# Attention and score products of TensorE in one group, and both output copies ahead of the queries on ScalarE

**Profile.** How to read it: one execution, slowest core, us unless ns; L and a number is a source line. 1 busy time by engine, 2 the same in 40 slices (tenths; PEclk the granted TensorE clock), 3 DMA queues, 4 the chain that set the end, 5 groups by cost and what they waited for, 6 DMA issues and landing times.

```text
span 710.0 us, 37903 instructions; the slowest of 8 cores (705.0 to 710.0 us)
## 1 busy us (share of the span) xinstructions
PE 688.8 (97%) x15440; PEld 601.9 (85%) x15440; DVE 650.1 (92%) x1352; ACT 644.4 (91%) x1442; POOL 572.9 (81%) x642
## 2 busy tenths in 40 slices
PE   5799999999999999999999999999999999999996
PEld 4688888888888888888888888888888888888884
DVE  4699999999999999999999999999999999999995
ACT  1599999999999999999999999999999999999994
POOL 2588898888987979888888888888898888889771
PEclk9899999999999999999999999999999999999998
DMA  8310220111111111111011011000000000011111
GB/s 227 108 33 3 51 61 15 39 50 38 44 50 38 38 51 43 38 51 49 28 55 50 27 50 54 27 15 26 27 15 26 27 14 27 26 37 37 43 43 47
DMA packets 22319, 30.67 MB, mean 43 GB/s; under 512 B 4823, under 2 KB 21000, under 8 KB 22152
## 3 DMA queue, kind: packets, MB, share of 16 engines
q1 hardware_dynamic: 21032, 27.85, 12.9%
q10 hardware_dynamic: 1120, 0.40, 0.3%
HBM read 15.36 MB, written 12.85 MB: 40 GB/s over the span
## 4 chain that ended last, share of the span: by engine, by line
PE 77%; DVE 12%; issue 3%; POOL 3%; DMA 2%; ACT 2%; ACTq 1%; SPq 0%
PE low_banks L804 13%; PE low_banks L778 12%; PE low_banks L790 12%; PE o_banks L820 11%; PE q_bank L832 10%; PE q_bank L766 5%; POOL probs L473 3%; PE q_bank L769 3%; DVE sums L702 3%; PE q_bank L767 3%; PE k_bank L767 2%; PE k_bank L766 2%; PE k_bank L769 2%; DVE neg_max L663 2%; DVE logits L671 2%
## 5 line engine op out<-in xcount | busy, mean ns | idle before, releaser
L473 POOL TENSOR_TENSOR probs<-probs,inv_sums 128x392 f32<-128x392 f32 x256 | 212.7, 852 | 104.7 <-DVE inv_sums L710 104.7
L702 DVE TENSOR_REDUCE sums<-probs 128x8 f32<-128x392 f32 x256 | 136.5, 533 | 18.3 <-ACT probs L515 13.9
L671 DVE TENSOR_TENSOR logits<-low_banks,neg_max 128x392 f32<-128x392 f32 x256 | 132.9, 561 | 4.4
L790 PE MATMUL low_banks<-ident,probs 113*113 113x113 f32 x1024 | 129.8, 266 | 4.0 <-POOL probs L473 2.6
L790 PEld LDWEIGHTS low_banks<-ident,probs 113*113 113x113 f32 x1024 | 123.4, 179 | 10.2 <-POOL probs L473 5.9
L515 ACT ACTIVATE probs<-logits 128x392 f32<-128x392 f32 x256 | 124.5, 546 | 3.2 <-DVE logits L671 2.6
L463 POOL TENSOR_TENSOR xn_lo<-xn,xn_hi 128x392 fp32r<-128x392 f32 x128 | 121.1, 946 | 5.7 <-ACT xn_hi L548 5.7
L663 DVE TENSOR_REDUCE neg_max<-low_banks 128x16 f32<-128x784 f32 x128 | 123.2, 962 | 1.5
L523 ACT COPY probs_t<-low_banks 128x392 f32<-128x392 f32 x256 | 112.3, 485 | 5.4 <-PE low_banks L790 4.9
L778 PE MATMUL low_banks<-k_pair,q_t 64*49 64x98 f32 x4096 | 115.3, 250 | 0.7 <-ACT k_pair L528 0.5
L346 POOL TENSOR_SCALAR xn<-x1r,cur_mean_B,cur_rstd_B 128x392 f32<-128x392 f32 x64 | 109.3, 1708 | 1.3 <-issue 1.3
(11 more groups left out here) (95 smaller groups left out, 1213.7 us busy)
## 6 DMA issues: line engine op xcount, KB each, us to landing
out<-y_t SPq DMA_DIRECT2D x64, 196.0 KB, 3.6
xr<-in_x SPq DMA_DIRECT2D x56, 206.5 KB, 3.5
xr<-in_x SPq DMA_DIRECT2D x8, 295.0 KB, 3.8
bias_tab<-in_bias_rev SPq DMA_DIRECT2D x49, 0.8 KB
mask_tab<-in_mask SPq DMA_DIRECT2D x1, 392.0 KB, 8.4
w_qkv_B<-in_qkv_w_B SPq DMA_DIRECT2D x1, 192.0 KB, 6.9
w_qkv_A<-in_qkv_w_A ACTq DMA_DIRECT2D x1, 192.0 KB, 6.1
group_avg<-in_group ACTq DMA_DIRECT2D x1, 64.0 KB, 3.9
```

Of the source, the lines that this page charges most:

```text
L473: nc.gpsimd.tensor_tensor(heads, heads, inv, ALU.mult).then_inc(probs_done, 1)
L671: nc.vector.tensor_tensor(logits[:, half], pair_scores(half).rearrange("p (j h k) -> p j h k", h=2, k=N), top, ALU.add).then_inc(shifted, 1)
L702: nc.vector.tensor_reduce(sums[:, 2 * half:2 * half + 2, :].rearrange("p h j -> p (h j)"), heads_of(st, half).rearrange("p h j k -> p (h j ...
L790: last = nc.tensor.transpose(pt_banks[0:PAIR_ROWS, half, b * 128:b * 128 + PAIR_ROWS], probs[st.n % 2][0:PAIR_ROWS, 2 * half + h, 2 * pp:2 ...
```

**Timings so far.**

| what | us |
|---|---|
| time, median of 3 (lowest to highest) | 713.02 (712.72 to 714.25) |
| the profiled execution's own time | 711.8 |
| its span on the slowest core | 710.0 (the cores: 705.0 to 710.0) |
| PE (TensorE matmul) busy | 688.8 (97%) |
| PEld (TensorE weight load, overlaps PE) busy | 601.9 (85%) |
| DVE (VectorE) busy | 650.1 (92%) |
| ACT (ScalarE) busy | 644.4 (91%) |
| POOL (GpSimd) busy | 572.9 (81%) |
| granted TensorE clock, mean, per core | 0.983 to 0.994 of full speed |

**Reference program.**

```python
def _attn(x, qkv_w, qkv_b, proj_w, proj_b):          # both layers, cut
    xw = window_partition(x)                          # (windows, N=49, 128)
    qkv = (xw @ qkv_w + qkv_b).reshape(-1, N, 3, 4, 32)
    q, k, v = qkv[:, :, 0], qkv[:, :, 1], qkv[:, :, 2]
    attn = einsum('wnhd,wmhd->whnm', q, k) * scale    # A: + mask, B: + rel_bias
    attn = softmax(attn, axis=-1)
    out = einsum('whnm,wmhd->wnhd', attn, v).reshape(-1, N, 128)
    return window_reverse(out @ proj_w + proj_b)

x = x + shifted_attn(_gn(x), ...)   # layer A, x is (64, 56, 56, 128) f32
x = x + attn_with_bias(_gn(x), ...) # layer B
```

**Patch.** TensorE: `attend(prev)` and `scores()` become one group, `attend_and_score(prev, nxt)`. For each of 4 window pairs it goes through the 4 quarters of the array, issues one score product and then the two attention products of another quarter, and it waits for the inputs of both at its start. ScalarE: the copy of the second half of the attention outputs, `take_outputs(., 1)`, moves from the end of the step in which the products were made to the next step, behind `high_part(after)` and ahead of `take_outputs(., 0)` and `copy_queries(nxt)`.

```diff
--- before.py
+++ after.py
@@ -566,6 +566,7 @@
                 if after is not None:
                     high_part(after)
                 if before is not None:
+                    take_outputs(before, 1)
                     take_outputs(before, 0)
                 if nxt is not None:
                     if nxt.stream == "B" and nxt.strip == 0:
@@ -583,8 +584,6 @@
                 at_phase(cur, (MEAN, VAR), stat_copy(act), order="BA")
                 if nxt is not None:
                     copy_values(nxt)
-                if prev is not None:
-                    take_outputs(prev, 1)
             walk(step)
 
 
@@ -768,18 +767,50 @@
                 at_least(pe, lo_done, st.n + 1)
                 return nc.tensor.matmul(bank[:, 0:TOK], w_high[:, cols], xn_lo[st.n % 2][:, :], start=False, stop=True)
 
-            def scores():
-
-                wins = {place(win): win for win in range(WINS)}
-                for j in range(PAIRS):
-                    for half, hp in ((0, 0), (1, 1), (0, 1), (1, 0)):
-                        win = wins[j, half]
-                        channels = slice(2 * hp * HD, (2 * hp + 2) * HD)
-                        last = nc.tensor.matmul(
-                            score_banks[half * WPAD:half * WPAD + N, hp, j * 2 * N:(j + 1) * 2 * N],
-                            q_t[channels, win * N:(win + 1) * N],
-                            k_pair[channels, win].rearrange("p h k -> p (h k)"), start=True, stop=True)
-                last.then_inc(scores_done, 1)
+            CORNERS = ((0, 0), (1, 1), (0, 1), (1, 0))
+
+            def score(pair, corner):
+
+                half, hp = CORNERS[corner % 4]
+                win = {place(w): w for w in range(WINS)}[pair, half]
+                channels = slice(2 * hp * HD, (2 * hp + 2) * HD)
+                return nc.tensor.matmul(
+                    score_banks[half * WPAD:half * WPAD + N, hp, pair * 2 * N:(pair + 1) * 2 * N],
+                    q_t[channels, win * N:(win + 1) * N],
+                    k_pair[channels, win].rearrange("p h k -> p (h k)"), start=True, stop=True)
+
+            def attend(st, block, corner):
+
+                half, a = CORNERS[corner % 4]
+                keys = slice(a * WPAD, a * WPAD + N)
+                for h in (2 * half, 2 * half + 1):
+                    channels = slice(h * HD, (h + 1) * HD)
+                    last = nc.tensor.matmul(
+                        o_banks[channels, a, block * N:(block + 1) * N], v_sb[st.n % 3][keys, block, channels],
+                        probs_t[keys, h // 2, h % 2, block // 2, block % 2, :], start=True, stop=True)
+                return last
+
+            def attend_and_score(prev, nxt):
+
+                if prev is not None:
+                    at_least(pe, v_copied, prev.n + 1)
+                    at_least(pe, pt_copied, 2 * prev.n + 2)
+                    at_least(pe, o_copied, 2 * prev.n)
+                if nxt is not None:
+                    at_least(pe, shifted, 2 * nxt.n)
+                    at_least(pe, q_copied, nxt.n + 1)
+                    at_least(pe, k_copied, 2 * nxt.n + 2)
+                for pair in range(PAIRS):
+                    for corner in range(4):
+                        last = pair == PAIRS - 1 and corner == 3
+                        if nxt is not None:
+                            scored = score(pair, corner)
+                            if last:
+                                scored.then_inc(scores_done, 1)
+                        if prev is not None:
+                            attended = attend(prev, pair, corner + 2)
+                            if last:
+                                attended.then_inc(o_done, 1)
 
             def transpose_probs(st, half):
 
@@ -805,22 +836,6 @@
                                             tokens[:, b * 2 * WPAD:(b + 1) * 2 * WPAD],
                                             w[:, 2 * CH:3 * CH], start=True, stop=True)
                 last.then_inc(v_done, 1)
-
-            def attend(st):
-
-
-                at_least(pe, v_copied, st.n + 1)
-                at_least(pe, pt_copied, 2 * st.n + 2)
-                at_least(pe, o_copied, 2 * st.n)
-                for block in range(PAIRS):
-                    for a in range(2):
-                        keys = slice(a * WPAD, a * WPAD + N)
-                        for h in range(HEADS):
-                            channels = slice(h * HD, (h + 1) * HD)
-                            last = nc.tensor.matmul(
-                                o_banks[channels, a, block * N:(block + 1) * N], v_sb[st.n % 3][keys, block, channels],
-                                probs_t[keys, h // 2, h % 2, block // 2, block % 2, :], start=True, stop=True)
-                last.then_inc(o_done, 1)
 
             def project_outputs(st, nxt):
 
@@ -855,14 +870,7 @@
                 if nxt is not None:
                     values(nxt, prev)
                 group_averages(pe, cur, prev)
-                if prev is not None:
-                    attend(prev)
-                if nxt is not None:
-                    at_least(pe, shifted, 2 * nxt.n)
-                    at_least(pe, q_copied, nxt.n + 1)
-                    at_least(pe, k_copied, 2 * nxt.n + 2)
-                if nxt is not None:
-                    scores()
+                attend_and_score(prev, nxt)
             walk(step)
 
 
```

**Predicted.** The prediction took TensorE to bound the kernel where the change acts. Of 0.35 us less per step it expected 0.15 to show, over 128 steps 19 us: 713 - 19 = 694 us, 8 times in 10 between 682 and 722.

**Outcome.** Run time went up by 187.8%.

The changed kernel takes 2051.83 us (median of 4, 2050.41 to 2051.94) against 712.87 before: a ratio of 2.8775, 95% interval 2.8724 to 2.8826. It is 1,339 us slower, or 10.5 us for each of the 128 steps. Left out from here on are executions in which the cores of one die showed a lower granted clock than the others and took longer (the kernel before once took 770.3 us, with one die at 0.87 to 0.89).

What follows compares the result with a forecast made beforehand.

Steps and rivals of the forecast that it cites:

- strongest way to slower: Array can't hold 64x64 and 64x32 products at once and drains at each shape change; about 1,065 us; slower overall 0.30.
- TensorE bounds the kernel: Where the change acts, TensorE is busy 82.80 of 83.00 us; attention 0.74 and score products 0.82 us of each step.
- It lets score products run beside attention products: In the merged group, four quarters work at once: 1.02 us of passes each, about 1.2 us with overhead, 0.35 less.
- the sign: In the trace before, first full product after the scores takes 0.38 us, the next 0.18; a change may cost 0.1.
- Only part of the gain shows: Per step, ScalarE has 0.26 us idle before it is full; 0.15 us expected for each of 128 steps, 19 us.
- The merged group waits for the shifted logits: At the merged group's start: logits ready just 0.08 us before attention starts now, 374.79 against 374.87.
- The moved output copy only rearranges: On ScalarE: moving an output copy only rearranges its work; no size given.
- The price of the slower way: In each step, 31 added shape changes at 0.1 us or more give 3.1 us, less 0.35; about 1,065 us.

**Why the prediction was wrong.**

The prediction gave 694 us, in a range of 682 to 722, and named the right mechanism only as its strongest way to slower, at 1,065 us. The main cause of the measured 2,051.8 us is that TensorE doesn't run 64x64 score products and 64x32 attention products side by side: at each change of shape it lets the products before run out first, and 31 such changes stand in each group. With the score products cut to 32 queries, so that all products are 64x32 (17 of the 49 query rows are then left out), the same instructions in the same order took 698.4 us; with the attention products widened to 64 channels, so that all are 64x64 (half the outputs are then of the wrong head), 752.0 us; with the weaving undone, 726.2 us.

- **TensorE bounds the kernel, and the two groups of 1.56 us are on its path.** Right: woven in runs of four score products and eight attention products, the group took 2.27 us, 0.71 more, which is 91 us over 128 steps, and the kernel took 88 us more. In the changed kernel the chain of waits is 98% TensorE.
- **"It lets score products run beside attention products", with 1.02 us of passes in a quarter and about 1.2 us in all.** This is the step that failed. It took the four quarters as free for any product. Its sum also gives no reason for a gain: 1.02 us is what the passes of the two separate groups fill already, so the 0.35 us could only come out of the other 0.54 us. With one shape some of that does go: with score products of 32 queries the woven group took 1.26 us. With two shapes a turn of one score and two attention products took 0.505 us at the full clock, 8.1 us for the 16 turns. The trace of before had the sign: the first full product after the scores took 0.38 us and the next 0.18.
- **Only part of the gain shows, 0.15 of 0.35 us a step, as ScalarE fills up.** The share came out near, the reason isn't shown. With score products of 32 queries the group was 0.30 us shorter, 38 us over 128 steps, and the kernel 14 us faster than before (19 of 45 us had been expected), with ScalarE busy for 79.7 of 83 us. But TensorE's idle time grew by 18 us, and by 17 in the kernel without the weaving, so the next point can account for most of what is missing.
- **The merged group waits for the shifted logits, ready 0.08 us ahead of it.** It was named and given no term of its own. With the weaving undone and this wait at the head kept, the kernel was 13 us slower than before, with 17 us more of TensorE's idle time; at one step shown, TensorE stood idle for 0.75 us ahead of attention products that don't read the logits.
- **The moved output copy only rearranges.** Right: with that copy alone moved, the kernel gave a ratio of 1.0001 (0.9987 to 1.0016).
- **The price of the slower way, 0.1 us for each change of shape, 1,065 us.** The mechanism was right and the sum lacked two terms. (It also counted 31 added changes; the group of before had one already, so 30 are added.) By estimates from eight passes of 128 columns in 0.89 us, a score product streams for 0.17 us and two heads side by side for 0.086. So 0.26 of the 0.505 us of a turn is streaming; the other 0.25 is two changes, 0.12 us each. The 32 changes give 4.0 us a step, near the price named. But products of the same step then no longer share the array, 16 x 0.26 = 4.1 us of streaming in place of 1.56, which adds 2.5. Together 6.5 us a step, 830 us, would give about 1,545. The rest, 4.0 us a step or some 510 us, is an estimate by difference and goes with the granted clock, which fell from 0.99 to 0.68. Rows of one step agree: from 1017.25 to 1023.42 us the work outside the group took 6.17 us, against 3.63 before (5.19 - 1.56), and the group behind it, up to 1032.65, took 9.23 us, against 8.1 at the full clock. That is 3.7 us in all. No run held the clock while it kept the 31 changes, and why the clock fell stays open.

The Trainium skill, page "TensorEngine Tiling (Array Packing)", section "Key Properties", states that changing the tiling mode, and not only the tile, drains TensorE. By that rule every one of the 31 changes between 64x64 and 64x32 is a drain, and the trace agrees: a score product alone, between two changes, takes 0.30 us, of which 0.17 are its passes by the estimate above.

The chances, 0.62 for faster and 0.30 for slower, were too kind for a gain that hung on one property of the array that had not been tested, and the range left out the case it had priced at 1,065 us.

**What to carry to other kernels.**

Before weaving small TensorE products, look at the shape of array piece that each takes, and weave only those of one shape. Padding to get there can cost more than it brings: with all products 64x64 the woven kernel took 752 us against 713 for two plain groups, and the 698 us with 64x32 leave query rows out. Keep products of different shapes in long runs: 1 change of shape in a group went with 713 us, 7 with 801, 15 with 1,049 and 31 with 2,052. When two groups are merged, let each product wait for its own inputs; one wait for both at the head went with 13 us here. When a rival mechanism has a sign in the trace, price all that follows from it: the stall, the parallel work that is lost, and the clock.

**What the runs showed of the hardware.**

- A run of score products between two changes of shape costs nearly the same with one to four of them in different quarters: 0.30 us for one, 0.30 for two in diagonal quarters, 0.32 for four. All 16 in one run took 0.82.
- Weight loads didn't run ahead across a change: in the changed kernel they stop, as from 1007.29 to 1007.43 us, until the first product of the other shape starts.
- The granted clock fell inside the woven groups, though TensorE had a product under way all the time. Windows of the changed kernel, in order, with the clock in the third column from the end:

```profile
999.89:1006.20 6.31, 6.31 (x25) 5.54 (x26) 4.22 (x8) 4.43 (x9) 0.00 (x0) 0.55 0.00 0
1006.20:1008.71 2.51, 2.51 (x31) 1.51 (x32) 0.79 (x3) 1.00 (x2) 2.27 (x3) 1.00 0.03 7
1008.71:1017.25 8.54, 8.54 (x68) 4.57 (x67) 0.26 (x1) 0.00 (x0) 1.98 (x2) 0.51 0.00 0
1017.25:1023.42 6.17, 6.17 (x26) 5.40 (x26) 4.11 (x7) 4.43 (x9) 0.00 (x0) 0.57 0.00 0
```

  The clock rises towards the end of a stretch of full-size products (first and last window) and falls within the woven group behind it. It stays low into the next step, so full-size products pay too: a pass of a query product takes 0.33 us in place of 0.18. With 15 changes in a group the clock stayed at 0.99.
